# Gate matmuls two experts ahead and behind the mix, and later turns for the output bias, in a two-layer graph and expert kernel

## The diff under test

In the first experts the spread of the gates is issued after the mix of the same step, for the expert two ahead in place of one ahead. At a group's end the spread of the next group's expert 0 so comes behind the mix of expert 7, and that of expert 1 after it. The first group's second spread is issued at the end of the attention. In the closing experts the turn of the gates comes before the mix of expert 3 in place of expert 1, the copy after the relu of expert 5 in place of 2, the bias matmul before the mix of expert 5 in place of 3, and the addition before that of expert 6 in place of 4.

```diff
@@ attention_pe @@
             spread_pe(pe, 0, 0)
+            spread_pe(pe, 0, 1)
             turn_back_pe(pe, A, pairs - 1, 1)
@@ experts_pe @@
-                if e + 1 < EXPERTS:
-                    spread_pe(pe, g, e + 1)
-                elif e + 1 == EXPERTS and g < LAST:
-                    spread_pe(pe, g + 1, 0)
                 if e < EXPERTS:
                     mix_pe(pe, g, e)
+                if e + 2 < EXPERTS:
+                    spread_pe(pe, g, e + 2)
+                elif e + 1 >= EXPERTS and g < LAST:
+                    spread_pe(pe, g + 1, e + 1 - EXPERTS)
                 if e == OUT_AT and g > 0:
                     moe_turn_pe(pe, g - 1)
@@ scalar @@
                 own_fire_act(act, e)
-                if e == 2:
+                if e == 5:
                     bias2_act(act, OWN_BIAS_BANK, OWN)
@@ tensor @@
-                if e == 1:
+                if e == 3:
                     bias2_turn_pe(pe, OWN_BIAS_BANK, OWN)
-                if e == 3:
+                if e == 5:
                     bias2_pe(pe, OWN_BIAS_BANK, OWN)
@@ vector @@
-                if e == 4:
+                if e == 6:
                     bias2_dve(dve, OWN_BIAS_BANK, OWN, (own["weighed_in"], OWN * e))
```

## The program it belongs to

```python
# first layer's experts (tokens = layernorm(x)), dense over 8 experts
probs = softmax(tokens @ router_w.T); rw, re = top_k(probs, 2); rw = rw / rw.sum(-1)
combine = zeros((N, 8)).at[arange(N)[:, None], re].set(rw)
out = tokens
for e in range(8):
    h = gelu(tokens @ w1[e] + b1[e])
    out = out + combine[:, e:e + 1] * (h @ w2[e] + b2[e])
# second layer's experts, hidden width 256: gates from the two largest logits
h = relu(einsum('td,edh->teh', x_flat, W1) + b1)
y = einsum('teh,ehd->ted', h, W2) + b2
out = einsum('ted,te->td', y, combine)
# x = x + attention0(ln(x)); x = x + experts0(ln(x))
# x = x + attention1(ln(x)); x = x + experts1(ln(x))
```

## The kernel as it stood

| | before |
|---|---|
| time, median of 3 (us) | 262.42 (262.40 to 264.08) |
| the profiled execution: time, span (us) | 262.39, 260.6 |
| spans of the 8 cores (us) | 259.5 to 260.6 |
| TensorE matmuls busy | 234.2 us, 90% |
| VectorE busy | 198.2 us, 76% |
| ScalarE busy | 154.0 us, 59% |
| GpSimd busy | 123.1 us, 47% |
| first experts, on TensorE | from about 145.6 to 222.6 us of the span |
| closing experts, on TensorE | from 243.8 to 257.7 us |
| TensorE idle from 125 to 240 us until `hid_ring` of VectorE | 3.3 us in 5 waits, the longest 1.3 |

### Profiler output for the unedited kernel

How to read it: one execution, slowest core, us unless ns; L and a number is a source line. 1 busy time by engine, 2 the same in 40 slices (tenths; PEclk the granted TensorE clock), 3 DMA queues, 4 the chain that set the end, 5 groups by cost and what they waited for, 6 DMA issues and landing times. The chain is left out here.

```text
span 260.6 us, 4866 instructions; the slowest of 8 cores (259.5 to 260.6 us)
## 1 busy us (share of the span) xinstructions
PE 234.2 (90%) x1579; PEld 160.1 (61%) x1579; DVE 198.2 (76%) x620; ACT 154.0 (59%) x265; POOL 123.1 (47%) x168
## 2 busy tenths in 40 slices
PE   1899789999999998999989979869979999899795
PEld 1656547787777775877767534334533534696595
DVE  1988999889989999998867368886598376746543
ACT  1456676667686885757676665635634736763451
POOL 2799999776566897562011501591391050210100
PEclk9999999999999999999999999999999999999999
DMA  6974675364444413930000000000000000000000
GB/s 166 268 241 165 241 209 161 148 239 163 161 163 161 161 52 128 317 153 1 3 0 3 1 0 0 3 0 0 1 4 0 1 0 3 1 3 0 0 3 20
DMA packets 6798, 21.78 MB, mean 84 GB/s; under 512 B 1491, under 2 KB 4214, under 8 KB 4470
## 3 DMA queue, kind: packets, MB, share of 16 engines
q1 hardware_dynamic: 6624, 21.28, 24.5%
q10 hardware_dynamic: 150, 0.20, 0.4%
HBM read 21.35 MB, written 0.13 MB: 82 GB/s over the span
## 5 line engine op out<-in xcount | busy, mean ns | idle before, releaser
L453 POOL TENSOR_SCALAR mask_slot<-slotA 128x256 bf16<-128x256 int32 x56 | 65.1, 1162 | 22.2 <-DVE mx L499 19.1
L540 ACT ACTIVATE pT<-bank 128x512 f16<-128x512 f32 x64 | 38.1, 598 | 30.6 <-PE bank L522 30.3
L562 PE MATMUL bank<-pT,v 128*128 128x256 f16 x384 | 51.4, 273 | 0.0
L535 DVE TENSOR_TENSOR pT<-bank,pT 128x512 f16<-128x512 f32 x64 | 42.9, 685 | 9.0 <-ACT pT L540 8.0
L478 PE MATMUL bank<-xT,tT 128*128 128x512 f16 x192 | 44.1, 379 | 0.5 <-DVE tT L391 0.5
L522 PE MATMUL bank<-ident,z 128*128 128x128 f32 x256 | 38.4, 274 | 4.8 <-DVE pT L535 4.0
L562 PEld LDWEIGHTS bank<-pT,v 128*128 128x128 f16 x384 | 37.5, 98 | 3.8
L833 PE MATMUL bank<-hid_ring,w2a 128*128 128x512 f32 x64 | 33.6, 606 | 3.5 <-DVE hid_ring L822 3.3
L522 PEld LDWEIGHTS bank<-ident,z 128*128 128x128 f32 x256 | 29.7, 140 | 10.8 <-issue 6.0
L499 DVE CUSTOM_DVE_ANT_0 z<-bank,mask_slot 128x512 f32<-128x512 f32 x56 | 35.2, 684 | 0.6
L808 ACT ACTIVATE hid_ring<-bank,b1a 128x512 f32<-128x512 f32 x32 | 21.9, 689 | 18.0 <-PE bank L801 17.4
(11 more groups left out here) (220 smaller groups left out, 377.7 us busy)
## 6 DMA issues: line engine op xcount, KB each, us to landing
slotA<-in_adj SPq DMA_DIRECT2D x16, 1024.0 KB, 6.3
x<-in_x SPq DMA_DIRECT2D x4, 256.0 KB, 5.3
w1b_raw<-in_w1b SPq DMA_DIRECT2D x1, 1024.0 KB, 10.1
w2b<-in_w2b SPq DMA_DIRECT2D x1, 1024.0 KB, 12.1
raw<-in_w1a SPq DMA_DIRECT2D x1, 512.0 KB, 7.4
w2a<-in_w2a SPq DMA_DIRECT2D x1, 512.0 KB, 7.2
raw<-in_wqkv ACTq DMA_DIRECT2D x1, 192.0 KB, 4.6
out<-x SPq DMA_DIRECT2D x1, 128.0 KB, 1.9
```

The costliest lines, as they stand in the source:

```text
L453: return eng.tensor_scalar(mask_of(n)[:, cols], adj_slot[:, n % ADJ_RING, cols], 0.0, MASKED, ALU.is_le, ALU.mult)
L535: eng.tensor_tensor(pT16[:, u // 2, keys, 1, rows], src, pT16[:, u // 2, keys, 0, rows], ALU.subtract).then_inc(A.s[f"spilled{q % 2}"], 1)
L540: eng.activation(pT16[:, u // 2, keys, 0, rows], src, ACT.Copy).then_inc(A.s["spilled_hi"], 1)
L562: mm = pe.matmul(bank[6 + w][:, 0:PAIR * P], v16[:, j, s, :], pT16[:, w, j, t, :], start=j == 0 and n == 0, stop=j == TILES - 1 and n == 2)
```

## Expected

It took TensorE's queue, broken by waits for GpSimd's norm chains, to bound the first experts. Terms of -0.46 - 0.4 + 1.3 + 0.2 gave +0.6 us, about 263.0 us; it predicted 262.9 us, 261.2 to 264.0 us.

## Timing with the edit

Slower: a run takes 0.53% more time than it did.

The kernel became a little slower. The median is 264.05 us (263.66 to 264.50, 11 runs) against 262.42 us (262.17 to 264.08, 11 runs) for the kernel before. The ratio, taken over the executions of both and not from the two medians, is 1.0053 (95% interval 1.0038 to 1.0068), or about 1.4 us.

What follows compares the result with a forecast made beforehand.

Steps and rivals of the forecast that it cites:

- the sum: Whole kernel: -0.46 - 0.4 + 1.3 + 0.2 = +0.6 us, giving about 263.0 us.
- The next group's first spread comes 0.7 us later: Group ends: spread behind a 1.02 us mix delays weighing, norm statistics and GpSimd's centring; loses 0.7 + 0.6 us.
- What a wait costs is its length: TensorE's queue, first experts: no matmul added or removed, only waits move; delays add to existing waits for GpSimd.
- the wait of 1.44 us: Group ends: TensorE already waited 1.44 us and 1.67 us for GpSimd, so the second group's delay comes out in full.
- The wait of 0.46 us before the last mix is won: Before the mix of expert 7, scores queued behind a late weighing: the change wins 0.46 us.
- 0.4 us is won in the closing experts: TensorE stood 0.40 us for the gates; two more mixes and hidden layers go ahead, winning about 0.4 us.
- The additional spread ahead of the attention's last turn costs 0.2 us: Attention's last turn: one more spread ahead costs 0.2 us, by 0.23 us between starts of a spread and its mix.
- The other side, near 260.4 us, by weighings that run ahead: Rival: GpSimd's chain has slack or statistics start no later; weighings ahead remove half of 3.3 us of waits.

## Looking back

### Why the prediction was right and wrong

It forecast 262.9 us, in a range of 261.2 to 264.0 us, and most likely no change of over 1%. The measured ratio of 1.0053 puts the time at 263.8 us against the 262.42 us of before; the median itself is 264.05 us, at the upper edge of the range. So the side and the change of under 1% were right, and the loss of 1.4 us was more than twice the 0.6 us of the sum. What the sum was made of, the order of the work, cost 0.4 us. The other 1.0 us came from TensorE's clock, for which the sum had no term, so that the range still held was in part luck.

**The main cause.** TensorE's clock fell to half on some cores, in the third group of the first experts, after a stop of 2.11 us for GpSimd's centring. In the profiled execution five of eight cores had a granted clock of 0.79 to 0.82 from 192 to 200 us, and from that stop to the last norm's turn of the first experts core 7 took 24.38 us, which core 5 did at full clock in 22.92 us. Filling the stop with seven matmuls whose result is thrown away left GpSimd's work as late as it was, kept the clock at 1.00 in that stretch on all cores of the profiled execution, and brought the ratio from 1.0053 (1.0038 to 1.0068) to 1.0015 (1.0005 to 1.0025). So about 1.0 of the 1.4 us is the clock, and the rest the order of the work. All eight cores do the same work and the slowest counts, so a fall on any one is enough.

The cores whose clock did not fall show the order of the work by itself. The stretch is TensorE's, from its turn of normed rows in the first group to the one for the core's own rows, ahead of the closing experts. First before (core 5):

```profile
150.72 0.63 PE L222 MATMUL bank<-ident,pre_xn 128*128 128x128 f32 x4 [1.08 <-ACT post_xn L592]
...
242.27 0.44 PE L222 MATMUL bank<-ident,pre_xn 128*128 128x128 f32 x2 [1.09 <-DVE pre_xn L203]
```

Then after (core 5):

```profile
149.94 0.63 PE L222 MATMUL bank<-ident,pre_xn 128*128 128x128 f32 x4 [0.85 <-ACT post_xn L592]
...
242.08 0.44 PE L222 MATMUL bank<-ident,pre_xn 128*128 128x128 f32 x2 [1.09 <-DVE pre_xn L203]
```

The same stretch before and in every kernel that was run with the changed spreads (the score operations are VectorE's masks and maxima for the second layer's attention):

| kernel | us for the stretch, cores at full clock |
|---|---|
| before | 91.53 to 91.62, eight cores |
| after | 92.13 to 92.21, three cores |
| after, the stop filled with matmuls | 92.13 to 92.19, eight cores |
| after, score operations one step later | 92.25 to 92.32, eight cores |
| after, first spread of a group put back ahead of the mix | 91.83 to 91.84, four cores |
| after, both of the last two edits | 91.00 to 91.12, eight cores |

At full clock the change lost 0.6 us there and won 0.3 us in the closing experts, which agrees with the 0.4 us that was left when the stop was filled. The five cores whose clock fell took 93.25 to 93.62 us, 1.1 to 1.5 us more than those where it did not.

**Why the stop became 2.11 us.** Two things lengthen it.

- The next group's first gate spread stands behind the mix of expert 7, and the norm statistics start later. Putting only this spread back ahead of the mix, with the score operations moved out of the way in both kernels, took the stop from 1.12 to 0.28 us and the ratio from 1.0025 to 0.9964.
- GpSimd's centrings then meet VectorE's two score operations and take 2.73 us in place of 1.74. With the score operations one step later they took 1.74 us, and the stop was 1.12 us.

With the spread put back alone, and the score operations where they were, GpSimd came through first. VectorE's score operation took 1.75 us, TensorE stopped 1.72 us for the product, the clock fell on four of eight cores, and the ratio was 1.0031. Each remedy alone leaves a loss; both together give 0.9964.

Point by point:

- *The next group's first spread comes 0.7 us later, and the delay comes out in full in the second group and nearly so in the third, 0.7 + 0.6 us.* Right in mechanism, and right in sum when this step is taken alone. With the score operations out of the way and the clock at 1.00, TensorE took 19.69 against 19.28 us from the turn in the first group to the first one in the second, and 14.85 against 14.00 us from the second turn of the second group to the first one of the third, with the spread behind and ahead of the mix: 0.41 + 0.85 = 1.26 us, for 1.3 forecast. The times of those two kernels differ by 1.6 us. From before to after less of it was left: at full clock the way from the turn in the first group to the first one in the second grew by 0.48 us, and that from the second turn of the second group to the turn for the core's own rows by 0.10 us. In the third group the longer stop for the centring (2.11 against 0.48 us) stood in for a stop for a product of 1.30 us and one of 0.63 us, which went.
- *What a wait costs is its length.* This is the step that failed. The sum took the wait of 1.44 us and those behind it as idle time that grows by so much, and had no term for TensorE's clock, nor for two engines that slow each other when their operations fall together. The clock term was about 1.0 us in the time and 1.1 to 1.5 us on a core that had it.
- *The wait of 0.46 us before the last mix is won.* It went, but nothing was won. TensorE reaches the next stage earlier and stands there for ScalarE's exponential, 0.53 us, which was no wait before. From the last turn of the first experts to the turn of the last bank core 7 took 7.79 us after against 8.60 before, and from there to the gates of the closing experts 21.19 against 20.39: 0.81 won, 0.80 given back.
- *0.4 us is won in the closing experts.* The stop of TensorE for the gates went. From the gates' matmuls to the end of the last mix it took 258.95 - 245.20 = 13.75 us after and 257.68 - 243.64 = 14.04 us before, 0.29 us. With this part alone the stretch was as short on all eight cores, and the ratio was 0.9993 (0.9981 to 1.0006), so the time shows 0.2 us and can't tell it from zero.
- *The additional spread ahead of the attention's last turn costs 0.2 us.* It cost nothing. TensorE reached the next norm's turn with a wait of 0.85 us in place of 1.07 us: the chain of that wait runs through ScalarE, which was busy when the turn ended, and the 0.2 us came out of the wait.
- *The other side, near 260.4 us, by weighings that run ahead.* It did not come. TensorE's waits for products fell from 3.3 to 2.0 us, for about 1.6 us hoped, but those for the centring of the next group grew from 1.9 to 3.9 us.

What stays open: spreading two ahead, with the first spread of a group ahead of the mix and the scores where they were, took 0.3 us longer than before at full clock (91.83 against 91.55 us), and with the scores moved 0.5 us less. What the moved scores alone would give the kernel before was not tried. Nor do the runs show why the same stop takes the clock down on one core and not on another.

### What to carry to other kernels

Price a stop of TensorE twice: its length, and what the clock does behind it. A reordering that moves waits together, or makes one of 0.5 us into one of 2.1, can cost more behind the stop than in it, and on eight cores one that falls sets the time. Before a producer is put behind a long matmul to spare TensorE's queue, follow its consumers to the next engine's chain; here VectorE's statistics and GpSimd's centring hung on the one spread of a group's end. Where a clock falls on some cores only, read the cost of the order from the cores where it did not. And look at which operations of VectorE and GpSimd will fall together after the shift, since the victim changes with the order in which they start.

### What the runs showed of the hardware

The length of one stop does not say whether the clock falls. In the second group TensorE stood 1.80 us and, 6 us later, 1.67 us, and the granted clock from 164 to 176 us was 1.00 on all eight cores. In the third group a stop of 2.11 us took it down on five of eight cores, stops of 0.27 and 1.72 us with 1.3 us of matmuls between them on four, and stops of 0.49 and 1.29 us on one of eight in one run and on none in another. Where the longest stop in the third group was 1.12 us or less it fell on none. The same stop on equal cores had the one effect or the other, so a fall has to be reckoned with as a chance on each core, and with eight cores the time moves with that chance. After a fall the granted clock was 1.00 again in the next stretch of 8 us, from 200 us on.

VectorE and GpSimd slowed each other where a VectorE operation with two inputs in SBUF met GpSimd's work: the score operation took 0.66 us alone and 1.75 us behind GpSimd's addition, and the four centrings took 1.74 us alone and 2.73 us against the score operations.
